# Two elementwise steps placed on GpSimd, and a new order of the instructions on all engines

**Trace summary.** One profiled execution on the slowest core, in us unless ns is written; L12 is line 12 of the kernel. 1 busy time (PEld: TensorE's weight loads), 2 busy tenths in 40 slices (PEclk: granted clock), 3 DMA queues, 4 the chain that ended last, 5 costly groups with the idle time before them and its releaser, 6 DMA issues.

```text
span 91.8 us, 1564 instructions; the slowest of 8 cores (91.0 to 91.8 us)
## 1 busy us (share of the span) xinstructions
PE 79.6 (87%) x517; PEld 72.3 (79%) x517; DVE 63.9 (70%) x200; ACT 53.2 (58%) x125; POOL 51.8 (56%) x93
## 2 busy tenths in 40 slices
PE   3996998999997999979999999999999999995000
PEld 3984887898994789748999999999999998994000
DVE  0825458979487868686997997035916978898990
ACT  4111573746877998998965789967026418634100
POOL 6996639788987898899998601980000020020350
PEclk9999999999999999999999999999999999999955
DMA  2789999982000000000000000000000001001003
GB/s 36 191 224 318 296 273 331 341 281 94 6 0 4 4 0 0 7 0 0 0 0 0 0 7 0 0 0 0 0 0 0 7 0 57 0 4 57 0 0 114
DMA packets 2460, 6.08 MB, mean 66 GB/s; under 512 B 274, under 2 KB 1042, under 8 KB 2324
## 3 DMA queue, kind: packets, MB, share of 16 engines
q1 hardware_dynamic: 2448, 5.98, 20.9%
q10 hardware_dynamic: 4, 0.01, 0.1%
HBM read 5.46 MB, written 0.52 MB: 65 GB/s over the span
## 4 chain that ended last, share of the span: by engine, by line
PE 59%; DVE 12%; POOL 9%; DMA 7%; ACT 4%; issue 4%; POOLq 1%; SPq 1%; DVEq 0%
PE bank L1301 20%; PE bank L1341 14%; DMA x_adjt<-in_x_adj_t 7%; POOL rstd L371 5%; PE bank L1129 4%; DVE bn L772 2%; PE bank L1249 2%; PE bank L1277 2%; PE bank L1190 2%; POOL var_eps L365 1%; PE bank L1258 1%; DVE room L783 1%; PE bank L1120 1%; PE bank L1123 1%; PE bank L1114 1%
## 5 line engine op out<-in xcount | busy, mean ns | idle before, releaser
L382 POOL TENSOR_TENSOR rstd<-var_eps,minus_half 128x2 f32<-128x2 f32 (+1 forms) x5 | 3.3, 668 | 24.2 <-DVE var_eps L976 24.1
L1301 PE MATMUL bank<-conv_h,w_hi 128*128 128x256 f32 x52 | 15.1, 291 | 0.0
L1301 PE MATMUL bank<-conv_l,w_hi 128*128 128x256 f32 x52 | 14.7, 283 | 0.0
L1301 PE MATMUL bank<-conv_h,w_lo 128*128 128x256 f32 x52 | 14.7, 283 | 0.0
L357 POOL TENSOR_TENSOR w_lo<-w_raw,w_hi 128x384 fp32r<-128x384 f32 (+1 forms) x13 | 13.1, 1033 | 0.0
L1301 PEld LDWEIGHTS bank<-conv_h,w_hi 128*128 128x128 f32 x52 | 9.9, 190 | 0.0
L1301 PEld LDWEIGHTS bank<-conv_h,w_lo 128*128 128x128 f32 x52 | 9.8, 189 | 0.1
L1301 PEld LDWEIGHTS bank<-conv_l,w_hi 128*128 128x128 f32 x52 | 9.8, 189 | 0.0
L371 POOL TENSOR_TENSOR rstd<-var_eps,minus_half 128x2 f32<-128x2 f32 x12 | 9.3, 776 | 0.5
L398 POOL TENSOR_TENSOR room<-room 96x512 f32<-96x512 f32 x4 | 5.6, 1403 | 5.2 <-ACT room L544 5.2
L594 ACT ACTIVATE room<-bank 128x512 f32<-128x512 f32 (+1 forms) x5 | 2.6, 512 | 6.9 <-PE bank L1341 6.9
(11 more groups left out here) (150 smaller groups left out, 248.8 us busy)
## 6 DMA issues: line engine op xcount, KB each, us to landing
x_adjt<-in_x_adj_t SPq DMA_DIRECT2D x4, 384.0 KB, 7.0
w_raw<-in_w_split SPq DMA_DIRECT2D x1, 1280.0 KB, 14.0
adj<-in_adj SPq DMA_DIRECT2D x2, 512.0 KB, 12.8
w_raw<-in_w_split SPq DMA_DIRECT2D x1, 576.0 KB, 15.7
mask<-in_mask SPq DMA_DIRECT2D x2, 256.0 KB, 12.0
out_x<-room SPq DMA_DIRECT2D x3, 128.0 KB, 1.7
w_all<-in_w_full SPq DMA_DIRECT2D x1, 320.0 KB, 8.2
out_x<-room SPq DMA_DIRECT2D x2, 64.0 KB, 1.8
```

The source lines that it names most:

```text
L1301: op = pe.matmul(out.rearrange("p (g n) -> p g n", g=2), block_of(wp, w), part[which][:, :, k:k + half], start=(at == 0 and n == 0 and gro ...
```

**Starting point.**

| what | value |
|---|---|
| time, median of 3 runs | 93.83 us (93.35 to 93.93) |
| the profiled execution's own time | 93.58 us |
| span of the profiled core | 91.8 us (all cores: 91.0 to 91.8) |
| TensorE matmul (PE) busy | 79.6 us, 87% |
| VectorE (DVE) busy | 63.9 us, 70% |
| ScalarE (ACT) busy | 53.2 us, 58% |
| GpSimd (POOL) busy | 51.8 us, 56% |
| share of the chain that ended last | PE 59%, DVE 12%, POOL 9%, DMA 7% |

**Reference program.**

```python
x = layernorm(x + prelu(adj @ (x @ W) + bias))                    # layer 0
x = layernorm(x + mlp((1 + eps) * x + adj @ x))                   # layer 1
x = layernorm(x + softmax(mask((x @ W) @ x.T * adj)) @ x)         # layer 2
# layer 3
h = relu(bn1(conv1x1(x)));  x_conv = relu(bn2(conv17(h)) + x)
s = x @ w_se.T + b_se;      A = exp(-squared_distance(s, s)) * adj
x_nmp = A @ relu(x @ w_msg.T + b_msg)
r, z = sigmoid(...), sigmoid(...)         # gates of [x_conv, x_nmp] and x
new = tanh(gi_n + r * gh_n)
x = layernorm(x + (1 - z) * new + z * x)
```

**Patch.** Two steps are issued by GpSimd instead of VectorE. `weigh_adj`, the product of nearness and adjacency, is the same instruction in another queue. `old_share`, one instruction with two operations on VectorE, is two instructions on GpSimd with a semaphore between them. The lists of calls of all engines have a new order: GpSimd, ScalarE, VectorE and TensorE. ScalarE's list and the first lines of TensorE's are left out below.

```diff
@@ -391,6 +391,22 @@
                                    even_odd[:, lo:hi, 0, :], even_odd[:, lo:hi, 1, :], ALU.add)\
                     .then_inc(sem("w_sums"), 1)
 
+            def old_share(p, lo, hi):
+
+                count = step(p, lo, hi)
+                pool.wait_ge(sem("gates"), count)
+                pool.tensor_scalar(p.x_share[:, lo:hi, :], p.gates[:, lo:hi, P:2 * P], 3.0, None, ALU.add)\
+                    .then_inc(sem("z_three"), 1)
+                pool.wait_ge(sem("z_three"), count)
+                pool.tensor_tensor(p.x_share[:, lo:hi, :], p.x_share[:, lo:hi, :], p.x3[:, lo:hi, :], ALU.mult)\
+                    .then_inc(sem("x_share"), 1)
+
+            def weigh_adj(p, g):
+                pool.wait_ge(sem("near"), 2 * p.k + g + 1)
+                at = graph_tiles(g)
+                pool.tensor_tensor(p.near[:, at, :], p.near[:, at, :], p.adjt(g), ALU.mult)\
+                    .then_inc(sem("adj_near"), 1)
+
             def multiply_factors(p, side):
 
                 pool.wait_ge(sem("factors"), 4 * p.k + 2 * ("right", "left").index(side) + 2)
@@ -399,49 +415,58 @@
 
 
             constants()
+            bias_rows()
             ones(a)
-            bias_rows()
             layer_parameters()
             add_self(a, 0)
+            conv_parameters()
             zero_edges(a)
+            rsqrt(0, a, 0)
             add_self(a, 1)
-            rsqrt(0, a, 0)
             rsqrt(0, a, 1)
+            ones(b)
             zero_edges(b)
             add_self(b, 0)
-            ones(b)
+            add_self(b, 1)
             rsqrt(0, b, 0)
-            add_self(b, 1)
             rsqrt(0, b, 1)
             rsqrt(1, a, 0)
             rsqrt(1, a, 1)
             sum_taps(0, 4)
             sum_taps(4, 8)
+            low_weights(0)
             rsqrt(1, b, 0)
+            low_weights(1)
             rsqrt(1, b, 1)
-            conv_parameters()
-            low_weights(0)
-            low_weights(1)
             low_weights(2)
-            low_weights(3)
             rsqrt(2, a, 0)
             rsqrt(2, a, 1)
+            low_weights(3)
             low_weights(4)
             low_weights(5)
             low_weights(6)
             low_weights(7)
-            rsqrt(2, b, 0)
             low_weights(8)
             low_weights(9)
+            low_weights(10)
+            rsqrt(2, b, 0)
+            rsqrt(2, b, 1)
+            low_weights(11)
             multiply_factors(a, "right")
-            rsqrt(2, b, 1)
             multiply_factors(a, "left")
-            low_weights(10)
+            low_weights(12)
+            weigh_adj(a, 0)
+            weigh_adj(a, 1)
             multiply_factors(b, "right")
-            low_weights(11)
-            low_weights(12)
             multiply_factors(b, "left")
+            weigh_adj(b, 0)
+            weigh_adj(b, 1)
+            old_share(a, 0, 2)
+            old_share(a, 2, 4)
             rsqrt3(a, 0, 2)
+            old_share(b, 0, 2)
+            old_share(b, 2, 3)
+            old_share(b, 3, 4)
             rsqrt3(a, 2, 4)
             rsqrt3(b, 0, 2)
             rsqrt3(b, 2, 3)
...
@@ -891,12 +916,6 @@
                 dve.tensor_tensor(part[rows, :], full[rows, :], part[rows, :].bitcast(F32), ALU.subtract)\
                     .then_inc(sem("feat_low"), 1)
 
-            def weigh_adj(p, g):
-                dve.wait_ge(sem("near"), 2 * p.k + g + 1)
-                at = graph_tiles(g)
-                dve.tensor_tensor(p.near[:, at, :], p.near[:, at, :], p.adjt(g), ALU.mult)\
-                    .then_inc(sem("adj_near"), 1)
-
             def low_nm(p):
                 low("nm_parts", p.nml[:, :], p.bank[:, 1, :], p.nmh[:, :], p, "nm_high")
 
@@ -939,12 +958,6 @@
                 dve.scalar_tensor_tensor(out=p.gated[:, lo:hi, :], in0=p.gated[:, lo:hi, :], scalar=0.5,
                                          in1=p.gate_banks(lo, hi)[:, :, 0:P], op0=ALU.mult, op1=ALU.add)\
                     .then_inc(sem("new_pre"), 1)
-
-            def old_share(p, lo, hi):
-
-                dve.wait_ge(sem("gates"), step(p, lo, hi))
-                dve.scalar_tensor_tensor(out=p.x_share[:, lo:hi, :], in0=p.gates[:, lo:hi, P:2 * P], scalar=3.0,
-                                         in1=p.x3[:, lo:hi, :], op0=ALU.add, op1=ALU.mult).then_inc(sem("x_share"), 1)
 
             def new_share(p, lo, hi):
 
...
@@ -994,107 +1007,98 @@
             norm0(a)
             scaled_part(b, 0)
             residual0(b, 0)
+            scaled_part(b, 1)
             statistics0(b, 0)
-            scaled_part(b, 1)
             residual0(b, 1)
+            statistics0(b, 1)
             negative_mask(a)
-            statistics0(b, 1)
             residual1(a, 0)
             statistics1(a, 0)
             norm0(b)
             residual1(a, 1)
             statistics1(a, 1)
+            norm1(a)
             mask_adjacency(a)
-            norm1(a)
+            mask_adjacency(b)
+            weigh_scores(a, 0)
             residual1(b, 0)
             statistics1(b, 0)
+            weigh_scores(a, 1)
             residual1(b, 1)
+            statistics1(b, 1)
+            invert_sums(a, 0)
+            residual2(a, 0)
+            norm1(b)
+            statistics2(a, 0)
             negative_mask(b)
-            statistics1(b, 1)
-            weigh_scores(a, 0)
-            norm1(b)
-            weigh_scores(a, 1)
-            invert_sums(a, 0)
-            mask_adjacency(b)
             invert_sums(a, 1)
-            weigh_scores(b, 0)
-            residual2(a, 0)
-            statistics2(a, 0)
             residual2(a, 1)
             statistics2(a, 1)
+            weigh_scores(b, 0)
+            norm2(a)
             weigh_scores(b, 1)
-            norm2(a)
+            low_x3(a)
+            high_odd(a)
             invert_sums(b, 0)
-            residual2(b, 0)
-            low_x3(a)
-            statistics2(b, 0)
-            high_odd(a)
+            low_odd(a)
             invert_sums(b, 1)
             even_less_odd(a)
-            low_odd(a)
-            residual2(b, 1)
+            next_even_less_odd(a)
             high_diff(a, 0)
             low_diff(a, 0)
+            residual2(b, 0)
+            high_diff(a, 1)
+            statistics2(b, 0)
+            residual2(b, 1)
             statistics2(b, 1)
-            next_even_less_odd(a)
-            high_diff(a, 1)
+            norm2(b)
             low_diff(a, 1)
-            norm2(b)
+            low_x3(b)
+            even_less_odd(b)
             low_features(a, "right")
-            low_x3(b)
-            base_xc(a)
+            high_odd(b)
             low_features(a, "left")
             next_even_less_odd(b)
-            high_odd(b)
-            even_less_odd(b)
+            low_odd(b)
+            high_diff(b, 1)
+            base_xc(a)
             high_diff(b, 0)
-            weigh_adj(a, 0)
-            low_odd(b)
-            weigh_adj(a, 1)
+            pre_xc(a)
             low_diff(b, 0)
-            pre_xc(a)
+            low_diff(b, 1)
             low_features(b, "right")
+            positive_xc(a)
             low_nm(a)
+            base_xc(b)
             low_features(b, "left")
-            positive_xc(a)
-            high_diff(b, 1)
             low_xc(a)
-            low_diff(b, 1)
             reset_state(a, 0, 2)
             before_new(a, 0, 2)
-            old_share(a, 0, 2)
-            base_xc(b)
+            pre_xc(b)
             new_share(a, 0, 2)
-            weigh_adj(b, 0)
+            positive_xc(b)
             mix(a, 0, 2)
-            weigh_adj(b, 1)
+            low_xc(b)
             statistics3(a, 0, 2)
-            pre_xc(b)
-            positive_xc(b)
-            norm3(a, 0, 2)
-            low_xc(b)
             low_nm(b)
             reset_state(a, 2, 4)
             before_new(a, 2, 4)
-            old_share(a, 2, 4)
             new_share(a, 2, 4)
             mix(a, 2, 4)
             statistics3(a, 2, 4)
             reset_state(b, 0, 2)
-            old_share(b, 0, 2)
             before_new(b, 0, 2)
-            norm3(a, 2, 4)
-            old_share(b, 2, 3)
+            norm3(a, 0, 2)
+            new_share(b, 0, 2)
             reset_state(b, 2, 3)
-            new_share(b, 0, 2)
+            mix(b, 0, 2)
             before_new(b, 2, 3)
             reset_state(b, 3, 4)
-            mix(b, 0, 2)
+            statistics3(b, 0, 2)
+            new_share(b, 2, 3)
             before_new(b, 3, 4)
-            new_share(b, 2, 3)
-            statistics3(b, 0, 2)
+            norm3(a, 2, 4)
             new_share(b, 3, 4)
-            old_share(b, 3, 4)
             mix(b, 2, 3)
             mix(b, 3, 4)
             statistics3(b, 2, 3)
...
@@ -1383,105 +1387,105 @@
             layer0_channels(b, 1)
             layer1_nodes(a, 1)
             layer1_hidden(a, 0)
+            layer1_bias(a, 0)
             layer1_hidden(a, 1)
-            layer1_bias(a, 0)
             layer1_out(a, 0)
             layer1_bias(a, 1)
```

(194 more changed lines are left out.)

**After the run.** Slower: a run takes 3.2% more time than it did.

The changed kernel takes 96.79 us (median, 96.68 to 96.92), the kernel before 93.88 us (93.35 to 93.93) on the same chips: a ratio of 1.0318 (95% interval 1.027 to 1.0365), slower by about 2.9 us. The forecast was 93.4 us with 92.2 to 95.0 us as its range, so the time lies outside it and on the other side of the kernel before. The ratios leave out the slowest executions, of the kernel before too; in two of them, of 101.0 and 102.7 us, half of the cores show a granted clock of 0.82 to 0.87.

What follows compares the result with a forecast made beforehand. TensorE was taken to bound the kernel from about 40 to 84 us, with an 8.0 us tail mainly of VectorE behind it. The sum was 93.8 - 0.1 (tail) - 0.3 (new order) = 93.4 us, range 92.2 to 95.0 us.

Steps and rivals of the forecast that it cites:

- TensorE bounds the kernel from 40 to 84 us: From about 40 to 84 us TensorE bounds; taking work from VectorE there gives nothing by itself; an 8.0 us tail follows.
- The nearness products become slower on GpSimd and cost nothing: Four products before the message sums: each 0.77 us later, about 1.5 us a pair, hidden behind convolution, counted as 0.
- The tail gets 0.1 us shorter: Behind 84 us: the last old share leaves VectorE, the step before the new state's tanh comes later; net -0.1 us.
- the loss of a gain: In the tail: the step at 84.91, now behind statistics ending about 86.27, gives back most of the 0.31 us share.
- The new order of layers 0 to 2 gives 0.3 us: In 20 to 30 us: pair a runs ahead of b into TensorE's small unused time, counted as -0.3 us.
- The strongest way to a slower time: Layers 1 and 2 empty TensorE, or message sums wait: 1.5 us, 95.3 us; slower by over 1% altogether 0.26.

Runs made afterwards that it cites:

- run 41: Not a follow-up run: the words say that TensorE had run 41 matmuls in 30 to 36 us in the kernel before.

**Why the prediction was wrong.**

The main cause of the slower time is the new order of layers 0 to 2, not the work that went to GpSimd. With both steps on GpSimd and the old order kept, the kernel took 94.25 us, a ratio of 1.0019 to the kernel before with 1 inside its interval. With the new order it took 96.79 us (1.0318). With the early part of the order (layers 0 to 2) put back alone it took 95.03 us (1.0122), so 1.76 of the 2.9 us are the early order. The rest is the order of layer 3, and it shows in the tail behind pair b's last tanh of the gates: 7.75 us with the two steps moved alone, 8.60 us with the new order of layer 3 (medians of the cores).

- *TensorE bounds the kernel from 40 to 84 us.* Right for the kernel before. It was busy for all of 60 to 70 us after the change too, and what it had not done by 40 us came out at the end: the last tanh behind it started 2.32 us later. But in the changed kernel the chain that ended last leaves TensorE already at 78.83 us.
- *The nearness products become slower on GpSimd and cost nothing, as convolution lies between the distances and the message sums.* Right. They took 1.29 us each instead of 0.69 us (1.46 us was estimated), and with the move alone no time was lost.
- *The tail gets 0.1 us shorter.* Right for the move alone (7.75 us instead of 7.85 us), wrong for the change: 8.63 us. The step before pair b's last new state stands behind the statistics, which the prediction counted, but only as the loss of a gain; it delays the last tanh of the new state to 88.59 us. What the prediction left out is pair a's last normalization (0.60 us), which now stands in front of b's last new share, and its inverse root, which stands behind all old shares of b on GpSimd, so that VectorE waited 0.42 us for it. The last old share itself took 1.06 us on GpSimd (87.08 to 88.14 us) where 0.8 us was estimated. With that root and that step moved forward, the tail of the kernel with the old early order went from 8.60 to 8.09 us (medians of the cores); the time went from 95.03 to 94.62 us.
- *The new order of layers 0 to 2 gives 0.3 us.* This is the main step that failed: the order cost 1.76 us. The prediction read TensorE's unused time in 20 to 30 us as something that a pair running ahead would fill. There it did (9.82 us of matmuls instead of 9.30 us), but it looked at no other window, and in 10 to 20 us (8.62 instead of 9.70 us) and in 30 to 40 us (8.46 instead of 9.41 us) more was lost. In the second of these the order takes away the filling. Pair a's scores pass through VectorE (maximum), ScalarE (exponentials), TensorE (turning) and ScalarE (copy) before the attention, and the old order keeps TensorE on pair b's queries and scores meanwhile. In the new order pair b is not ready: TensorE ran 31 matmuls in 30 to 36 us where it had run 41, with one wait of 0.96 us for the copy of the exponentials. When pair b's postponed layer 1, the last thing that filled this gap, was put back to its old place as well, TensorE's wait at the turning grew from 0.18 to 1.7 us, its clock fell on some cores, and the kernel took 99.12 us; the cores whose clock stayed up took 94.2 to 95.2 us, about like those of the changed kernel.
- A part of the early loss came from a thing the prediction did not look at: what GpSimd does at the same time. VectorE's two normalizations of pair a in layer 0 took 1.50 us instead of 0.61 us beside two GpSimd memsets (0.95 and 0.55 us) where only the shorter one had stood, and TensorE then waited 0.96 us (0.28 us before). The four masks took 4.64 us, where two pairs had taken 1.34 us each, beside GpSimd's sums of taps and low weights. With three calls moved so that the longer memset no longer ran beside the normalizations and the sums of taps no longer beside pair a's masks, these took their old durations, TensorE's matmuls in 10 to 20 us were back at 9.54 us (9.70 us in the kernel before, 8.62 us in the changed one), and the kernel took 96.19 us, 0.6 us less. The Trainium skill, in "SBUF — State Buffer", section "SBUF: two separate sides", describes a port pair that VectorE and GpSimd share as an exclusive lock, held for the whole instruction: it stops a VectorE instruction in a two-port mode, and one that reads two SBUF inputs if the GpSimd instruction reads SBUF. The trace agrees with that rule: the stretched instructions read SBUF only, the normalizations that read PSUM kept their 0.40 us, the first stretched normalization ended 0.08 us behind the second memset, and the second and the third mask each ended 0.6 us, the time of one mask in a row, behind the GpSimd instruction beside them.
- *The strongest way to a slower time.* The rival named this mechanism (pair b held back empties TensorE while a waits for its chain), with 95.3 us. It was the right one for the early part, where its 1.5 us stand beside a measured 1.76 us, but it was given 0.26 only, together with every other way to be slower by over 1%, and it had nothing for the tail. Its other half, that the message sums wait for the slower products, did not come: with the products moved alone the kernel lost nothing.

Left open: how the 1.76 us of the early order divide exactly. The old order of layers 0 and 1 alone gave 99.12 us, the old order of layer 2 alone 97.38 us; each mix had a stall of its own, so the parts do not add up. That the missing work of pair b behind pair a's scores holds what the three calls did not give back is read from the traces, and no run shows it by itself. Of the 0.85 us in the tail, 0.5 us came back with the two calls moved forward; the rest has pair a's normalization of 0.60 us on its way, and no run moved that.

**What to carry to other kernels.**

A new order is priced by asking at each wait of the bound engine what stands in front of it, not by its unused time in a window: where a chain across engines leaves that engine and comes back, its list should have ready work of the other stream in between. An operation moved off the critical path can be free, as here, while the order made around it costs 3%; so measure the move with the old order first. And when GpSimd's list changes, look at which VectorE instructions on the chain it now runs beside: one memset more in front of that point, on which nothing on the chain hung, more than doubled the two normalizations that everything waited for (1.50 instead of 0.61 us).

**What the runs showed of the hardware that was not expected.**

One wait can cost a second time through TensorE's clock, on some cores and not on others. In the kernel with the new early and the old late order, TensorE of the slowest core waited 1.8 us at 49.5 to 51.3 us, then the granted clock was 0.51 in 52 to 54 us and 0.63 in 54 to 56 us, about the lower of its two levels (1.2 of 2.4 GHz), while it was busy all the time; convolution matmuls then took 0.41 us instead of 0.28 us. Four of the eight cores had the same wait and stayed at 1.00 in every window. In the kernel with the old layers 0 and 1 all cores had the same waits of 1.7 and 1.0 us, and the clock fell on four of them. The slowest core's windows:

```profile
32.00:34.00 2.00, 0.87 (x4) 0.40 (x4) 0.92 (x7) 1.87 (x7) 1.77 (x7) 1.00 0.01 4
34.00:36.00 2.00, 1.12 (x5) 1.13 (x6) 0.00 (x0) 2.00 (x8) 1.92 (x5) 0.67 0.00 0
36.00:38.00 2.00, 2.00 (x11) 1.98 (x11) 0.94 (x4) 0.88 (x4) 0.95 (x1) 0.50 0.00 0
```

The price can be read off by counting from the same instruction on every core. From the turning of pair a's first exponentials to the end of the span, the four cores with the fall took 64.8 to 64.9 us and the other four 63.7 to 63.8 us: 1.1 us. In the first kernel, counted from the end of the 1.8 us wait, it is 46.3 to 46.5 us against 45.3 to 45.5 us: 1.0 us. The rest of the difference between the slowest and the fastest core of the second kernel (97.9 and 94.2 us) was there before: they came to that turning at 32.98 and 30.48 us. So the fall of the clock is about 1 us of what each of the two kernels lost. In the changed kernel itself the clock stayed at 1.00 in every window up to 80 us, so its loss is none of the clock's.
